# Gate and up products of the shared expert's first 512 tokens, moved from the ordering stage into the last two turns of the middle layers

## The diff under test

The four gate and up pairs of chunk 0 are made by up_shared, silu_shared and multiply_shared in the middle layers' turns 7 and 8, with the PSUM banks UV0 and UV1 of the middle layers; sg, hid and four semaphores are now created around both stages. In the ordering stage chunk 0 is left out on all three engines; chunk 1's gating products and the residual add of chunk 0 sit between the ordering steps, and the counting products follow chunk 0's down product.

```diff
+class SharedHidden:
+    def __init__(self, nc, ctx):
...
+        self.sg = [sb(f"sg{i}", [P, NBATCH * P]) for i in range(2)]
+        self.hid = [sb(f"hid{i}", [P, 4, NBATCH * P]) for i in range(2)]
+        self.s_g, self.s_u, self.s_sg, self.s_hid = (sem("gate_made"), sem("up_made"), sem("silu_done"),
+                                                     sem("hidden_done"))
...
 # middle layers, VectorE
+                def multiply_shared(c):
+                    dve.wait_ge(sh.s_sg, c + 1)
+                    dve.wait_ge(sh.s_u, c + 1)
+                    dve.tensor_tensor(sh.hid[0][:, c, :], sh.sg[c % 2][:], flat(UV[1]), ALU.mult) \
+                       .then_inc(sh.s_hid, 1)
...
                     if d is not None:
                         divide2(d)
+                    if d == CH - 1:
+                        multiply_shared(1)
                     if b is not None:
                         gated(b, 0)
                     if c is not None:
                         make_shift(c, 1)
+                    if c == CH - 1:
+                        multiply_shared(0)
                     if d is not None:
                         residual3(d)
...
                     if d is not None:
                         moments(d, 2)
+                    if d == CH - 1:
+                        multiply_shared(2)
                     if a is not None:
                         residual1(a)
...
+                    if i == CH:
+                        multiply_shared(3)
 # middle layers, ScalarE
+                def silu_shared(c):
+                    act.wait_ge(sh.s_g, c + 1)
+                    reached(act, sh.s_hid, c - 1)
+                    act.activation(sh.sg[c % 2][:], flat(UV[0]), ACT.Silu).then_inc(sh.s_sg, 1)
...
                 def turn(a, b, c, d, e):
+                    if c == CH - 1:
+                        silu_shared(0)
                     if c is not None:
                         copy_z(c)
...
+                    if d == CH - 1:
+                        for n in range(1, 4):
+                            silu_shared(n)
                     if d is not None:
                         normalize(d, 2)
                         copy_y4(d)
 # middle layers, TensorE
+                def up_shared(c):
+                    if c == 0:
+                        pe.wait_ge(shared_loaded, 3 * 16)
+                        pe.wait_ge(s_sv, 4 * CH)
+                        pe.wait_ge(s_y4t, 1)
+                    reached(pe, sh.s_sg, c)
+                    tokens = YT4[:, 0:B, :].rearrange("p t q -> p (t q)")
+                    pe.matmul(flat(UV[0]), w["WG"][:, 7, c * P:c * P + P], tokens, start=True,
+                              stop=True).then_inc(sh.s_g, 1)
+                    reached(pe, sh.s_hid, c)
+                    pe.matmul(flat(UV[1]), w["WU"][:, 7, c * P:c * P + P], tokens, start=True,
+                              stop=True).then_inc(sh.s_u, 1)
...
                 def turn(a, b, c, d, e):
+                    if c == CH - 1:
+                        up_shared(0)
                     if c is not None:
                         transpose2(c)
...
+                    if d == CH - 1:
+                        up_shared(2)
+                        up_shared(3)
                     if d is not None:
                         transpose3(d)
...
                     if c is not None:
                         spread_inverse(c)
+                    if c == CH - 1:
+                        up_shared(1)
                     if a is not None:
                         up(a, 0)
                         logits1(a)
...
 # ordering stage: sg, hid and the four semaphores are those of sh
-        sg = [sb(f"sg{i}", [P, NBATCH * P]) for i in range(2)]
-        hid = [sb(f"hid{i}", [P, HC, NBATCH * P]) for i in range(2)]
+        sg, hid = sh.sg, sh.hid
...
 # ordering stage, ScalarE
                 def chunk(i, par):
+                    if isinstance(i, int) and i == 0:
+                        return
                     for c in range(HC):
...
 # ordering stage, TensorE
                 def chunk(i, par):
+                    if isinstance(i, int) and i == 0:
+                        return
                     up(i, 0)
                     up(i, 1)
-                    if isinstance(i, int) and i == 0:
+                    down(i - 1, 1 - par)
+                    if isinstance(i, int) and i == 1:
                         pe.wait_ge(s_k, 3)
                         pe.wait_ge(s_oh, 1)
...
                         pe.matmul(pC[:].rearrange("p t e -> p (t e)"), ones[:], flat_oh, start=True,
                                   stop=True).then_inc(s_cnt, 1)
-                    else:
-                        down(i - 1, 1 - par)
                     up(i, 2)
                     up(i, 3)
 # ordering stage, VectorE
                 def chunk(i, par):
-                    if isinstance(i, int) and i == 0:
+                    if isinstance(i, int) and i < 2:
                         return
...
                     c, rest = divmod(steps[0] - SHARED_FROM, SHARED_EVERY)
                     if rest == 0 and 0 <= c < HC:
-                        gate(0, 0, c)
+                        gate(1, 1, c)
+                        if c == 1:
+                            add(0)
                     dve.wait_ge(s_d, steps[0])
```

More of the change, by code:

```diff
@@ L912, in store_dens, with sb, sem @@
             queue.dma_start(RD[:, at:at + 256], self.dens[half][64 * e:64 * e + 64, :]).then_inc(self.s_rd, 16)
+class SharedHidden:
+    def __init__(self, nc, ctx):
+        def sb(name, shape):
+            return ctx.enter_context(nc.sbuf_tensor("d_" + name, shape, F32))
+        def sem(name):
+            return ctx.enter_context(nc.semaphore("d_" + name))
+        self.sg = [sb(f"sg{i}", [P, NBATCH * P]) for i in range(2)]
+        self.hid = [sb(f"hid{i}", [P, 4, NBATCH * P]) for i in range(2)]
+        self.s_g, self.s_u, self.s_sg, self.s_hid = (sem("gate_made"), sem("up_made"), sem("silu_done"),
+                                                     sem("hidden_done"))
 def reached(eng, sem, value, total=None):
@@ L921, in reached, with middle_layers @@
     eng.wait_ge(sem, value)
-def middle_layers(nc, X, Y4, YT4, L2, ND, RD, att, mw, w, shared_loaded):
+def middle_layers(nc, X, Y4, YT4, L2, ND, RD, att, mw, w, shared_loaded, sh):
     with ExitStack() as ctx:
@@ L1577, with order_tokens @@
 NEXP = 8
-def order_tokens(nc, X, Y4, YT4, L2, slots, experts, YS, BASE, w, shared_loaded, experts_loaded, base_stored):
+def order_tokens(nc, X, Y4, YT4, L2, slots, experts, YS, BASE, w, shared_loaded, experts_loaded, base_stored, sh):
     with ExitStack() as ctx:
@@ L1619, in order_tokens @@
         s_slots, s_sc = sem("slots_done"), sem("scattered")
-        s_g, s_u, s_sg, s_hid = sem("gate_made"), sem("up_made"), sem("silu_done"), sem("hidden_done")
+        s_g, s_u, s_sg, s_hid = sh.s_g, sh.s_u, sh.s_sg, sh.s_hid
         s_do, s_res = sem("down_made"), sem("residual_done")
@@ L2020, in build @@
         w = {**w, "WG": WG, "WU": WU, "WD": WD}
-        with nc.sbuf_tensor("y4T", [P, TILES, P], F32) as YT4:
-            middle_layers(nc, X, Y4, YT4, L2, ND, RD, att, mw, w, shared_loaded)
+        with nc.sbuf_tensor("y4T", [P, TILES, P], F32) as YT4, ExitStack() as hidden:
+            sh = SharedHidden(nc, hidden)
+            middle_layers(nc, X, Y4, YT4, L2, ND, RD, att, mw, w, shared_loaded, sh)
             order_tokens(nc, X, Y4, YT4, L2, slots, experts, YS, BASE, w, shared_loaded, experts_loaded,
-                         base_stored)
+                         base_stored, sh)
         routed_experts(nc, WG, WU, WD, experts, YS, BASE, base_stored, out)
```

## The program it belongs to

```python
def _L1_ffn_ref(x, router_w, up_w, gate_w, down_w, shared_up_w, shared_gate_w, shared_down_w):
    logits = jnp.einsum('bsd,de->bse', x, router_w)
    ...
    routed = jnp.einsum('ebsh,ehd,ebs->bsd', hid, down_w, mask)
    shid = jnp.einsum('bsd,dh->bsh', x, shared_up_w) * jax.nn.silu(jnp.einsum('bsd,dh->bsh', x, shared_gate_w))
    shared = jnp.einsum('bsh,hd->bsd', shid, shared_down_w)
    return ALPHA * top1_val[..., None] * routed + shared

x = x + _L0_attn_ref(_layernorm(x), ...)
x = x + _L0_ffn_ref(_layernorm(x), ...)
x = x + _L1_attn_ref(_layernorm(x), ...)
x = x + _L1_ffn_ref(_layernorm(x), ...)
```

## Baseline

| | us |
|---|---|
| median of 3 runs | 927.21 |
| lowest, highest | 926.82, 930.52 |
| the profiled execution's own time | 933.43 |
| its span in the profile | 931.7 |
| TensorE busy | 823.1 (88%) |
| VectorE busy | 657.8 (71%) |
| ScalarE busy | 517.4 (56%) |
| GpSimd busy | 393.5 (42%) |

### Its profile

One profiled execution on the slowest core, in us unless ns is written; L12 is line 12 of the kernel. 1 busy time (PEld: TensorE's weight loads), 2 busy tenths in 40 slices (PEclk: granted clock), 3 DMA queues, 4 the chain that ended last, 5 costly groups with the idle time before them and its releaser, 6 DMA issues. The chain is left out here.

```text
span 931.7 us, 19063 instructions
## 1 busy us (share of the span) xinstructions
PE 823.1 (88%) x7050; PEld 433.6 (47%) x7050; DVE 657.8 (71%) x1090; ACT 517.4 (56%) x1067; POOL 393.5 (42%) x580
## 2 busy tenths in 40 slices
PE   4784699999999999999985899999769999899995
PEld 2441133333333333333323577777545666566663
DVE  2897989989999999999504689989736332355553
ACT  2661178888888888888883445555323221222221
POOL 4672022222222222222222487776641740466663
PEclk9896599999999999999986999999978999999998
DMA  4299211122222222220014100000007510222210
GB/s 149 89 191 398 52 35 39 34 42 41 45 44 44 44 45 44 44 44 11 10 29 124 30 24 25 24 2 1 1 1 261 177 57 23 69 57 58 63 53 7
DMA packets 52228, 58.93 MB, mean 63 GB/s; under 512 B 11910, under 2 KB 33550, under 8 KB 52076
## 3 DMA queue, kind: packets, MB, share of 16 engines
q1 hardware_dynamic: 46076, 47.67, 19.6%
q0 software_dynamic: 3456, 6.34, 2.3%
q10 hardware_dynamic: 2608, 3.74, 1.3%
HBM read 36.19 MB, written 24.84 MB: 66 GB/s over the span
## 5 line engine op out<-in xcount | busy, mean ns | idle before, releaser
L644 DVE TENSOR_REDUCE b_mx<-b_mb 128x2 f32<-128x1024 f32 (+2 forms) x288 | 336.7, 1219 | 34.4 <-PE b_mb L769 30.7
L734 ACT ACTIVATE b_probs<-b_st 128x512 f32<-128x512 f32 (+1 forms) x512 | 262.9, 572 | 77.3 <-PE b_st L788 74.5
L808 PE MATMUL b_acc<-b_probs,b_Vq 128*32 128x256 f32 (+1 forms) x2560 | 182.0, 372 | 8.1 <-ACT h_raw L718 6.5
L694 POOL TENSOR_SCALAR_AFFINE_SELECT b_probs<-b_probs 128x512 f32<-128x512 f32 x128 | 80.3, 634 | 212.6 <-ACT b_probs L734 192.3
L769 PE MATMUL b_mb<-b_KS,b_QS 48*128 48x128 bf16 (+3 forms) x1152 | 118.7, 288 | 20.2 <-DVE b_mx L644 12.0
L788 PE MATMUL b_st<-b_QS,b_KS 51*128 51x512 bf16 (+3 forms) x768 | 125.2, 332 | 1.0 <-ACT b_probs L730 0.6
L808 PEld LDWEIGHTS b_acc<-b_probs,b_Vq 128*32 128x32 f32 x2560 | 56.8, 109 | 83.2 <-issue 51.1
L769 PEld LDWEIGHTS b_mb<-b_KS,b_QS 48*128 48x128 bf16 x1152 | 42.4, 97 | 110.5 <-issue 69.2
L788 PEld LDWEIGHTS b_st<-b_QS,b_KS 51*128 51x128 bf16 x768 | 42.6, 95 | 63.3 <-ACT b_probs L734 36.4
L1968 ACT ACTIVATE e_sg<-e_pG 128x512 f32<-128x512 f32 x38 | 22.7, 597 | 74.9 <-PE e_pG L1949 74.9
L1989 DVE TENSOR_TENSOR e_h<-e_sg,e_pU 128x512 f32<-128x512 f32 x38 | 26.1, 688 | 48.0 <-PE e_pU L1951 48.0
(11 more groups left out here) (210 smaller groups left out, 1368.4 us busy)
## 6 DMA issues: line engine op xcount, KB each, us to landing
q_stacks<-a_parts SPq DMA_DIRECT2D x24, 256.0 KB, 8.6
k_stacks<-a_parts SPq DMA_DIRECT2D x24, 256.0 KB, 7.6
b_QS<-q_stacks SPq DMA_DIRECT2D x32, 192.0 KB, 3.7
b_KS<-k_stacks SPq DMA_DIRECT2D x32, 192.0 KB, 4.7
sorted_in<-in_pads SPq DMA_DIRECT2D x1, 2470.0 KB, 10.6
e_xin<-sorted_in SPq DMA_DIRECT2D x38, 65.0 KB, 1.9
attended<-h_raw SPq DMA_DIRECT2D x60, 36.0 KB
h_num<-attended SPq DMA_DIRECT2D x32, 64.0 KB, 2.3
```

Of the source, the lines that this page charges most:

```text
L644: dve.tensor_reduce(out, bank[:].rearrange("q e (b k) -> q e b k", b=many), AX.X, ALU.max) \
L694: gp.affine_select(out=diag, in_=diag, compare_op=ALU.is_ge, fill=0.0, base=0, pattern=[[0, 4], [1, P]], channel_multiplier=-1).then_inc(s ...
L734: act.activation(out[:, 2 * ps[0] + e, 512 - w:512], st[n % SBANKS][:, 0:w], ACT.Exp, scale=QSCALE).then_inc(s_exp, 1)
L808: ins = pe.matmul(acc[32 * n:32 * n + 32, a:b], Vq[u % 2][:, j, n, :], probs[g % PBUFS][:, n, a:b], start=(j == 0 and h == 0), stop=(j == ...
```

## Forecast, written ahead of the run

The prediction took VectorE's ordering steps, then one TensorE period per later block, to bound the ordering stage. It summed 927.2 - 10.4 + 1.5 - 2 = 916 us, 80% range 912 to 920.5.

## Timing with the edit

Change in run time: -0.8%.

The changed kernel took 920.61 us (median of 7 runs, 916.13 to 923.05) against 927.21 us; the ratio is 0.992, 95% interval 0.9904 to 0.9936, so 6 to 9 us faster. In a later session, beside some of the experiments, it was measured once more: ratio 0.9903 (0.988 to 0.9926). The profiled executions are 923.05 us after and 933.43 us before. That difference, 10.4 us, is more than the change is worth: in its trace TensorE's first product of the middle layers starts at 497.38 us in the kernel before and at 494.84 us in the changed one, and nothing ahead of it was changed.

What follows compares the result with a forecast made beforehand.

Steps and rivals of the forecast that it cites:

- One period of 10.4 us leaves the path: Ordering stage: block 0 moves out, block 1 takes its place under VectorE's ordering steps, so one 512-token block's period goes, -10.4 us.
- +1.5 us inside the ordering steps: Ordering steps: a residual add of 0.69 us, and counting products some 2 us late if TensorE is at half clock; +1.5 us.
- -2 us in the middle layers, since filled waits keep the clock up: Middle layers' last two turns: eight products fill TensorE's waits; 3.5 us of half-clock loss regained, less 1.5 us queueing: -2 us.
- The strongest way to be slower: Semaphore ring stalls three engines' queues each turn, late counting products delay the scatter over a period: about 932 us; slower 0.03.

## Review

### Why the kernel got faster, and by less than predicted

The main cause, by the traces: eight gate and up products of the first 512 tokens left a stretch in which TensorE was busy nearly all the time, and went into pauses of TensorE in another, where filling them kept its clock up. From its first product to its last down product the ordering stage shrank from 85.82 to 79.48 us (-6.3 us); with the eight products left out altogether, and the ordering stage as in the changed kernel, it was 79.79 us. From turn 7 to the ordering stage the middle layers shrank from 32.22 to 28.77 us (-3.45 us); with the eight products made there but their result not used, and the ordering stage as before, it was 28.77 us as well. At the start of the routed stage 2.2 us were lost between the two traces (15.10 to 17.26 us). The sum is -7.6 us; the two measured ratios, 0.992 and 0.9903, are -7.4 and -9.0 us. The prediction, 916 us, that is -11.2 us, had the direction right and the size too large; the kernel took 920.61 us, at the upper edge of the predicted range (912 to 920.5). That it came this near is in part luck: the ordering stage gave 2.6 us less than forecast and the routed stage's start took 2.2 us that were not forecast, while the middle layers gave 1.45 us more.

**"One period of 10.4 us leaves the path": mis-sized, the step that failed.** The prediction let the ordering stage lose all the time that one block of 512 tokens takes in it. This period holds eight products and a down product. Only the eight were moved, 8 x 0.86 = 6.9 us; the down product of the first block, 3.57 us, stayed in the stage and landed under the ordering steps, where TensorE had almost no idle time: from 701.20 to 719.83 us it was busy for 18.01 of 18.63 us. The prediction took VectorE's ordering steps to be the limit and treated TensorE's extra work as hidden. With 12 of the down product's 16 matmuls left out and the counting products ahead of it, the same stretch took 76.71 us, 2.0 us less than with the counting products moved alone and 9.1 us less than before, close to the predicted 8.9 for this stage (some 0.6 us of it is an earlier return of the clock in that trace). The -6.3 us add up: 6.9 us of products, some 0.45 us less of half clock at the stage's start, and some 1.0 us of new waits of TensorE for VectorE (1.16 and 0.44 us after, 0.48 and 0.15 us before). So VectorE's steps were a close second limit, but not the only one. In the Trainium skill, "Perfetto Trace Analysis", section "Optimization Strategy", the advice is to find the gaps between slices on the most contended engine within the timestamps of the regime of interest. Looked for in the trace of before, the gaps in this stretch sum to 0.6 us: the down product that stayed found no room in them.

**"+1.5 us inside the ordering steps": mis-sized too, and not a separate cost.** The steps got 3.7 us longer (15.1 to 18.8 us), 2.76 us of it waiting for the counting products behind the down product. The half clock that was blamed in advance had little part in it: the down product ran at full clock, in 3.57 us. Moving the counting products ahead of it removed this wait and made the stage only 0.8 us shorter, because VectorE then waited 1.55 and 0.26 us for TensorE's up products, and the steps still took 18.1 us. Taken together, the prediction had -10.4 + 1.5 = -8.9 us for this stage, and the trace has -6.3 us.

**"-2 us in the middle layers, since filled waits keep the clock up": right in mechanism, too small in size.** The prediction set 3.5 us of regained half clock against 1.5 us of queueing behind the new products. TensorE's pause ahead of the transposes of z fell from 2.48 to 0.79 us, the granted clock stayed at 1.00 in turn 7 where it had been 0.64 and 0.68, and three projections took 3.03 instead of 5.07 us. Further on the last attention output product took 1.12 instead of 2.07 us. The steps around these places took as long as before, to 0.2 us in all. The net gain, 3.45 us against the trace of before, is the whole 3.5 us that the prediction had put down to the half clock, so nothing was left of the 1.5 us that it allowed for queueing; against two other traces without the eight products there (31.13 and 31.29 us) it is some 2.4 us. Part of that difference is again the clock: the projections took 5.07 us in the first and 4.47 and 4.44 us in the others. In the timed runs this part does not show by itself: with the eight products made there but not used the kernel's ratio was 0.9985 (0.9968 to 1.0003), and in its trace the start of the routed stage gave 2.2 us back.

**Left out: the clock at the start of the routed stage.** TensorE waits 3.5 us there for the first tile, in both kernels, and the granted clock is at half after it. In the trace of before it came back early enough for the second tile's gate product (1.02 us), in that of the changed kernel it did not (1.91 us), which costs 2.2 us. Three products of 128x512 whose result is never read, put into that pause, cut the stretch to 14.1 us in both kernels and brought the changed kernel to a ratio of 0.987, the kernel before to 0.9979. The Trainium skill, "TensorE: Matmul & The Clock Gate", section "What's actually happening", says that the chip's activity monitor runs freely and does not restart with a kernel, so that the length of its half-clock start varies from run to run. After this pause inside a kernel the traces vary too: over six kernels without the extra products the stretch was 14.9 to 15.3 us in three and 17.2 to 17.55 us in four traces. With the ordering stage as before there was one of each, with that of the change three long ones, and with the counting products ahead of the down product two short ones. The long stretch appeared in both traces of the changed kernel, and before's only trace has the short one; so few traces cannot say whether that is chance, and whether the 2.2 us are a cost of the change stays open.

**The strongest way to be slower did not come.** It was that the ring of semaphores between gate, silu and hidden product stalls three engines and that the late counts delay the ordering steps by more than a period of 10.4 us. The middle layers got shorter, not longer (28.77 us, with the rest of the change or without it), and the steps took 3.7 us longer.

### What to carry to other kernels

When work is moved out of a pipelined stage, count what leaves the engine that is busy in that stretch, and not the stage's period; what stays behind (here a down product of 3.57 us) slides under whatever was thought to be the limit. Before believing a wait on a second engine (2.76 us here), look at how idle the first one is: here the wait sat behind a full queue, and changing the order moved most of it elsewhere. Independent products put into a pause of TensorE can pay twice, by leaving the full stretch and by keeping the clock up for what follows the pause.

### What was not expected of the hardware

- A pause of TensorE of 2.5 us was followed by half clock (0.64 and 0.68 granted in the two windows of 5 us from within it), one of 0.79 us was not; the difference was 2.0 us on three projections alone. The length of a pause alone does not sort them: after one of 1.61 us the clock fell too (0.55 over 4 us).
- The same pause of 3.5 us was followed by half-clock stretches that differed by some 2.2 us in length between seven traces with the same code in that place. That is as much as a whole term of the prediction.
- Code that no kernel here changed ended at 663.1 to 669.2 us in the nine traces, so two single traces can't be compared by their spans: those of before and after differ by 10.4 us, the timed runs by 6 to 9 us.
